# The last eight expert tiles: rows summed by TensorE in place of scatter and load

## The chip, the cores and the metric

The kernel runs on one core of a Trainium2 chip. The metric is device time in microseconds (us) of one launch, as the median of several runs. Beside it stands one profiled execution, with a record of most instructions and DMA transfers. PE is TensorE, DVE VectorE, ACT ScalarE, POOL GpSimd, SP SyncE.

## What is computed

A small language tower over 4 batches of 512 tokens, 128 channels, all float32: three embedding tables with a gate, a kernelised attention, a merged feed-forward layer, a gated linear attention, and last a mixture of experts, which the change works on. Cut to that:

```python
def _L1_ffn_ref(x, gate_w, w1, b1, w2, b2, ln_g, ln_b):      # x: (4, 512, 128), 8 experts, F = 512
    xf = layernorm(x, ln_g, ln_b).reshape(B * S, D)
    probs = jax.nn.softmax(xf @ gate_w, axis=-1)
    dispatch_w, expert_idx = jax.lax.top_k(probs, 2)
    combine = jnp.sum(one_hot(expert_idx, E) * dispatch_w[..., None], axis=1)
    out = jnp.zeros_like(xf)
    for e in range(E):
        y = jax.nn.gelu(xf @ w1[e] + b1[e], approximate=False) @ w2[e] + b2[e]
        out = out + combine[:, e:e + 1] * y
    return x + out.reshape(B, S, D)
```

Each token needs two of the eight experts, so there are 4096 pairs of token and expert (1024 per batch).

## The kernel before

The program is written by hand, engine by engine. Each engine runs a fixed list of turns (`ORDER`, lines 138 to 194). A turn such as K31.4 is section K, item 31, step 4. A section waits on semaphores and then issues its instructions, and an engine never passes a turn that waits. Sections T to H are the first layer, F and G the second attention, each per batch (G per quarter of a batch).

The experts go as follows. I (per batch) normalises the rows, takes the gate and the two best experts. R ranks each pair within its expert; POOL then deals the rows by indirect DMA into a table `xs` in DRAM, 512 KB and more per batch, grouped by expert (line 734, eight DMAs per batch). A dealt row has XW = 129 words: 128 channels and the row number in `yo`. Empty places in `xs` are filled beforehand with a number that is out of range (line 579, five DMAs from `ones`). Z0, Z1 and Z2 (DVE) work out which expert and which offset each tile of 128 rows has.

There are 39 tiles: 17 full ones out of batches 0 to 2 (phase 0), and 22 more when batch 3 is dealt. Per batch of tiles, X (SP, line 592) loads the tiles, and Q transposes them (PE, line 1018) and scales them (ACT). Per tile n:

- K.0, DVE (line 1744): copy the expert's w1, 128x512, into one of five buffers `w1s`.
- K.1, PE (line 1028): `K.up`, four products of 128x128x128. One float32 product leaves two records.
- K.2, ACT (line 1275): GELU, four activations.
- K.3, PE (line 1039): `K.down`, four products.
- K.4, DVE (line 1748): `K.y`, add the bias and write the result over the tile.
- W, POOL (line 742): scatter the tile's 128 rows by an indirect DMA into `yo`, at the row number that each carries.

At the end M (SP, line 606) loads the rows of a batch from `yo` into `yg`, 512 KB: M0 waits for all scatters of tiles below EARLY = 31, M3 (in two halves) for the rest too, because tiles from 31 on hold only rows of batch 3. Y multiplies by the two weights and adds to `h`: ACT (line 1284) scales the second expert's rows; DVE (lines 1758 and 1763) does two multiply-adds and one sum for each half of a batch. U (SP, line 622) stores `h`.

The orders end so before: PE `... K30.3 K31.3 K32.3 K34.1 K35.1 K33.3 K36.1 K37.1 K34.3 K35.3 K36.3 K38.1 K37.3 K38.3`; DVE `... K38.0 K33.4 K34.4 K35.4 K36.4 K37.4 K38.4 Y0.1 Y1.1 Y2.1 Y3.1`; ACT `... K37.2 K38.2 Y0.0 Y1.0 Y2.0 Y3.0`; POOL `... W31.0 W32.0 W22.0 W33.0 ... W38.0`.

Of the kernel before, what the change touches and what calls it, by code (L numbers as in the profile page):

```python
# [32 lines left out]
XW = D + 1  # L33
# [10 lines left out]
EARLY = 31  # L44
# [76 lines left out]
    "R.dve": ["m", "w"] + ["c%d" % t for t in range(T)] + ["rk", "at", "pk", "pr", "pi"],  # L121
# [12 lines left out]
    "Y.dve": ["a0", "a1", "h0", "a2", "a3", "h1"],  # L134
}
# [4 lines left out]
        "V5.0 V3.0 V4.0 V1.0 V7.0 V0.0 V6.0 V2.0 X0.0 X1.0 X3.0 X2.0 X4.0 X5.0 X6.0 X7.0 X10.0 X8.0 X9.0 M0.0 M1.0 "  # L140
        "M2.0 M3.0 M3.1 U0.0 U1.0 U2.0 U3.0 U3.1"),
    "pool": (
# [22 lines left out]
    "act": (  # L165
# [12 lines left out]
    "dve": (  # L178
# [18 lines left out]
def lm_tower(nc, a, out):  # L197
# [5 lines left out]
    with ctx:  # L203
# [49 lines left out]
        SIZE2 = 3056  # L253
# [12 lines left out]
        SIZE1 = 8604  # L266
# [82 lines left out]
        ids = sb("ids", [P, B, 2, T], I32)  # L349
# [41 lines left out]
        ones = w1s[0][:, 0:FILL_W]  # L391

# [40 lines left out]
        wq = sb("wq", [P, 4 * 512])  # L433
        wo1 = sb("wo1", [P, PAIRS, D])
# [97 lines left out]
        s_cap = ctx.enter_context(nc.semaphore("s_cap"))  # L532
        s_zero = ctx.enter_context(nc.semaphore("s_zero"))
# [18 lines left out]
        def _(sp):  # L552
# [22 lines left out]
            sp.wait_ge(s_qz, 1)  # L575
            part = xs.rearrange("r c -> (r c)").rearrange("(p k j) -> p k j", p=P, j=FILL_W)
            for i, n in enumerate(FILL):
                k = sum(FILL[:i])
                sp.dma_start(part[:, k:k + n, :], ones.unsqueeze(1).to_broadcast([P, n, FILL_W])).then_inc(s_zero, 16)

            def section_X(q, ph):
                f, j, m = BATCHES[q]
                for b in range(PHASES[f - 1][0] + 1 if f else 0, PHASES[f][0] + 1):
                    sp.wait_ge(s_deal[b], 16 * 2 * T)
                wait(sp, "Z%d.dve.oi" % (2 * f), 0)
                if FIRST[f] + j >= OWN:
                    wait(sp, "C.pe.kv", B - 1)
                else:
                    wait(sp, "T.peh.h", B - 1)
                for t in range(j, j + m):  # L590
                    at = sp.value_load(off[f][0:1, t:t + 1], min_val=0, max_val=E * CAP)
                    sp.dma_start(tiles(f, t, 1)[:, 0, :], xs[bass.ds(at, P), :]).then_inc(s_xg[q], 16)

            def section_M(b, ph):
                if b == 0:
                    for q in range(len(BATCHES)):
                        if FIRST[BATCHES[q][0]] + BATCHES[q][1] < EARLY:
                            sp.wait_ge(s_yo[q], 16 * BATCHES[q][2])
# [1255 lines left out]
```

## Time and profile before

| | us |
|---|---|
| median of 3 runs | 428.69 (427.77 to 431.25) |
| the profiled execution | 428.54 |
| its span, first to last instruction | 426.7 |
| K steps on PE, first to last | 309.85 to 414.48 |
| last sum on DVE ends | 424.49 |

The page of the profile gives busy time by engine, and the trace is read by engine in order of time, by stretch, and as the chain of waits that ended last. Matmul starts are recorded, their ends are modelled. A line of a timeline has the start, the time in all, engine, source line, operation, result and source, the count, and in brackets the idle time before with what ended it. "PEclk" is the TensorE clock that was granted (1.00 is 2.4 GHz, 0.50 is 1.2 GHz), as a mean of the stretch.

### The profile page before, as it was taken

Reading aid. Unit: us, or ns where it says so; the run is one execution under the profiler, and the core shown is the slowest. Engines: PE = TensorE matmul, PEld = TensorE weight load, DVE = VectorE, ACT = ScalarE, POOL = GpSimd, SP = SyncE. Lnnn points to the kernel's source line nnn. Section 1 sums busy time; section 2 is a strip of 40 time slices with the busy share of each in tenths; the row PEclk is TensorE's granted clock in tenths of the full one; section 3 lists DMA queues with packets and bytes.
Section 4 is the critical chain, followed back from the end, with each engine's and each line's share of the span. In section 5 each row is a group of like instructions: output and inputs, shape, how many; then the busy total and the mean of one; then the engine's idle time right before and its main releaser. Section 6 shows DMA issues by size and latency. Waiting matters only on the chain. (4 is left out here: it accounts for less than half of the span.)

```text
span 426.7 us, 8601 instructions
## 1 busy us (share of the span) xinstructions
PE 365.6 (86%) x2669; PEld 283.2 (66%) x2669; DVE 275.6 (65%) x879; ACT 212.9 (50%) x480; POOL 125.5 (29%) x135
## 2 busy tenths in 40 slices
PE   3997787899999999999999798685999396979970
PEld 2766674674579844796548675274898395969860
DVE  1676997698998658894899467973565522312236
ACT  1258585847784463434832146322194363645363
POOL 7861004111200102002032404524013525264561
PEclk9999999999999999999999799997899788897995
DMA  5699993000000000000460100001121122110045
GB/s 146 195 410 333 280 280 92 1 0 2 2 1 2 2 2 1 2 2 2 144 251 12 39 2 25 25 14 38 33 62 36 49 74 78 52 45 25 27 145 178
DMA packets 24116, 33.13 MB, mean 78 GB/s; under 512 B 4714, under 2 KB 18802, under 8 KB 23688
## 3 DMA queue, kind: packets, MB, share of 16 engines
q1 hardware_dynamic: 21032, 26.52, 20.5%
q0 software_dynamic: 3040, 6.06, 4.5%
q8 instruction: 23, 0.38, 0.4%
q14 instruction: 21, 0.17, 0.1%
HBM read 18.78 MB, written 14.24 MB: 77 GB/s over the span
## 5 line engine op out<-in xcount | busy, mean ns | idle before, releaser
L1275 ACT ACTIVATE ht<-bank,arena 128x128 f32<-128x128 f32 x156 | 43.7, 372 | 44.3 <-PE bank L1028 20.1
L1039 PE MATMUL bank<-big,ht 128*128 x312 | 45.8, 299 | 12.0 <-ACT ht L1275 6.7
L1039 PEld LDWEIGHTS bank<-big,ht 128*128 128x128 f32 x312 | 41.7, 210 | 14.9 <-issue 14.7
L734 POOL DMA_INDIRECT dealt<-xy,arena x32 | 32.3, 1008 | 54.3 <-DVE arena L1639 38.1
L742 POOL DMA_INDIRECT experts_out<-arena x27 | 27.0, 1001 | 34.8 <-DVE arena L1748 27.9
L934 PE MATMUL bank<-xT_f,wq 128*128 128x512 f32 x64 | 28.8, 595 | 0.4 <-DVE lb L1535 0.4
L724 POOL TENSOR_TENSOR arena<-arena 128x8 f32<-128x8 f32 x4 | 6.7, 1671 | 74.1 <-DVE arena L1563 68.9
L1549 DVE TENSOR_TENSOR arena<-bank,causal 128x512 f32<-128x512 f32 x32 | 20.2, 680 | 8.6 <-remote 8.2
L1744 DVE COPY w1s<-big 128x512 f32 x24 | 10.3, 433 | 21.2 <-PE bank L1028 11.1
L1528 DVE TENSOR_TENSOR_SCAN lb<-la 128x512 f32<-128x512 f32 x16 | 19.5, 1216 | 3.8 <-PE bank L971 1.9
L934 PEld LDWEIGHTS bank<-xT_f,wq 128*128 128x128 f32 x64 | 11.8, 190 | 14.6 <-issue 12.9
L1748 DVE TENSOR_TENSOR arena<-bank,b2e 128x128 f32<-128x128 f32 x27 | 7.5, 289 | 20.6 <-PE bank L1039 12.7
L1230 ACT ACTIVATE arena<-bank 128x512 f32<-128x512 f32 x16 | 9.4, 595 | 22.9 <-remote 10.5
L699 POOL TENSOR_TENSOR h<-h,lnw 128x512 f32<-128x512 f32 x4 | 5.1, 1272 | 53.4 <-DVE xn_d L1316 53.4
L979 PE MATMUL bank<-vv,arena 128*128 128x128 f32 x96 | 16.5, 313 | 4.1 <-issue 3.2
L963 PE MATMUL bank<-arena,vv 128*64 128x128 f32 x256 | 19.3, 293 | 0.8 <-issue 0.7
L1046 PEld LDWEIGHTS bank<-ident 128*128 128x128 f32 x144 | 18.6, 207 | 1.5 <-issue 1.0
L633 POOL DMA_INDIRECT arena<-in_tables,idx x16 | 17.4, 1086 | 4.9 <-issue 4.4
L1046 PE MATMUL bank<-ident 128*128 128x128 f32 x144 | 18.7, 290 | 0.0
L1028 PE MATMUL bank<-arena,w1s 128*128 128x128 f32 x136 | 17.7, 285 | 0.8 <-issue 0.8
L963 PEld LDWEIGHTS bank<-arena,vv 128*64 128x64 f32 x256 | 15.3, 146 | 4.1 <-issue 3.8
L947 PE MATMUL bank<-lb,la 64*128 64x128 f32 x256 | 18.0, 286 | 0.0
(304 smaller groups left out, 893.2 us busy)
## 6 DMA issues: line engine op xcount, KB each, us to landing
dealt<-w1s SPq DMA_DIRECT2D x3, 1741.5 KB, 16.4
big<-in_tv SPq DMA_DIRECT2D x2, 2048.0 KB
big<-in_ew SPq DMA_DIRECT2D x16, 256.0 KB, 5.9
dealt<-w1s SPq DMA_DIRECT2D x2, 1548.0 KB, 22.5
arena<-dealt SPq DMA_DIRECT2D x27, 64.5 KB, 1.8
wq<-in_wq SPq DMA_DIRECT2D x1, 1024.0 KB, 17.0
vv<-experts_out SPq DMA_DIRECT2D x2, 512.0 KB
out<-h SPq DMA_DIRECT2D x3, 256.0 KB, 3.6
```

Source lines behind the costliest of these rows:

```text
L633: pool.indirect_dma_start(e_in[b][:, t, :], None, a["tables"], bass.IndirectOffsetOnAxis(ap=idx[:, b * T + t:b * T + t + 1], axis=0)).then ...
L734: pool.indirect_dma_start(xs, bass.IndirectOffsetOnAxis(ap=goal[b][:, k, t:t + 1], axis=0), xy[b % 2][:, k, t, :], None).then_inc(s_deal[b ...
L742: pool.indirect_dma_start(yo, bass.IndirectOffsetOnAxis(ap=at[:, D:XW].bitcast(I32), axis=0), at[:, 0:D], None, bounds_check=2 * B * S - 1 ...
L934: did(pe.matmul(p[:], wq[:, at * 512 + j * P:at * 512 + (j + 1) * P], xT_f[:], start=True, stop=True), "F.peq.%s%d" % (name, j), b)
L947: last = pe.matmul(half[m][:, j * P:(j + 1) * P], kk[rows, j, tk], qq[rows, j, tk], start=True, stop=True)
L963: last = pe.matmul(p[m * HD1:(m + 1) * HD1, j * P:(j + 1) * P], vv[:, c, (2 * j + m) * HD1:(2 * j + m + 1) * HD1], sim[k][:, m, j, :], sta ...
L1028: last = pe.matmul(p[:, c * P:(c + 1) * P], w1s[n % WAYS][:, c * P:(c + 1) * P], tiles(g, j, 1)[:, 0, 0:D], start=True, stop=True)
L1039: last = pe.matmul(p[:, 0:D], hid[n % DEEP][:, c * P:(c + 1) * P], big[:, bass.ds(e * FF + (E * FF + c * D), D)], start=(c == 0), stop=(c ...
L1046: pe.matmul(bank[7][:, 0:P], ident[:], ident[:], start=True, stop=True)
L1275: last = act.activation(hid[n % DEEP][:, c * P:(c + 1) * P], of("K.up", n)[:, c * P:(c + 1) * P], ACT.Gelu, bias=eb1[:].rearrange("p e c - ...
L1528: did(dve.tensor_tensor_scan(lb[:, j, :], la[:, j, :], la[:, j, :], 0.0, ALU.add, ALU.bypass), "F.dves.sum%d" % j, b)
L1549: did(dve.tensor_tensor(sim[n % 2][:, m], of("G.qk%d" % m, n)[:].rearrange("p (a b) -> p a b", a=PAIRS), causal[:].unsqueeze(1).to_broadca ...
```

## The change

Rows that are dealt now carry three words more than the channels (XW = 131): the number in `yo`, a spot (the token's place within its batch, plus 2, as a float) and the gate's weight. For tiles from LATE = 31 on there is no scatter (W31 to W38 are gone). In their place, for each of these eight tiles: J.0 (DVE) makes a placing matrix of 128x512, which holds a row's weight at the column of its token and zero elsewhere; J.1 (PE) multiplies it with the tile's results, four products into `bank[7]`, summed over all eight tiles. J0.2 (DVE) adds `bank[7]` to `h` of batch 3, in two halves, after Y3. Batch 3's rows of `yo` that no scatter writes must be zero, so they are zeroed early by a DMA. All of M waits only for tiles below 31. A table `cols` (2 to 513 on every partition) is loaded ahead of X9. All order tables are new.

```diff
-XW = D + 1
+XW = D + 3
-EARLY = 31
+LATE = (B - 1) * 2 * S // P + E - 1
+SPOTS = 4
@@ orders; sp: ... X7.0 X9.0 X8.0 X10.0 M0.0 M1.0 M2.0 M3.0 U0.0 U1.0 U2.0 U3.0 U3.1
@@ pool: L3.0 L2.0 ... I3.1 W0.0 W1.0 W3.0 R3.3 ... W24.0 W2.0 W22.0 W25.0 W26.0 W27.0 W28.0 W29.0 W30.0
@@ pe
+        "K26.3 K27.3 K30.1 K31.1 K28.3 K32.1 K33.1 K29.3 K30.3 K34.1 K31.3 K35.1 K36.1 J0.1 K32.3 K33.3 K34.3 J1.1 "
+        "J2.1 J3.1 K37.1 K35.3 K36.3 K38.1 J4.1 J5.1 K37.3 K38.3 J6.1 J7.1"),
@@ act: ... K35.2 K36.2 K37.2 Y0.0 K38.2 Y1.0 Y2.0 Y3.0
@@ dve: T0.0 T0.2 T1.0 T1.2 A0.0 A0.4 B0.1 B0.3 B0.5 T2.0 B0.7 ... R2.2 G12.1 G13.1 Z0.0 G14.1 Z1.0 ...
@@ dve: ... R3.2 K9.0 K4.4 K5.4 K10.0 K11.0 Z2.0 K6.4 K12.0 ...
+        "K17.4 K18.4 K19.4 K26.0 K27.0 K28.0 K20.4 K29.0 K30.0 K21.4 K22.4 K23.4 K24.4 K31.0 J0.0 K32.0 J1.0 K25.4 "
+        "K33.0 J2.0 K26.4 K34.0 J3.0 K27.4 K35.0 K36.0 K28.4 K37.0 K38.0 K29.4 K30.4 K31.4 K32.4 K33.4 J4.0 K34.4 "
+        "J5.0 K35.4 J6.0 K36.4 J7.0 K37.4 K38.4 Y0.1 Y1.1 Y2.1 Y3.1 J0.2"),
@@ SP, filling the table
-            sp.wait_ge(s_qz, 1)
+            sp.wait_ge(s_qz, 2)
...
+            sp.dma_start(yo.rearrange("(b p x) d -> b p x d", b=B, p=P)[B - 1], zeros.unsqueeze(1).to_broadcast([P, 2 * T, D]))\
+              .then_inc(s_zero, 16)
@@ SP, section_X
+                if FIRST[f] + j == LATE:
...
+                    sp.dma_start(cols, row("cols", S)).then_inc(s_cols, 16)
@@ SP, section_M
-                if b == B - 1 and ph == 0:
-                    for q in range(len(BATCHES)):
-                        if FIRST[BATCHES[q][0]] + BATCHES[q][1] >= EARLY:
-                            sp.wait_ge(s_yo[q], 16 * BATCHES[q][2])
@@ PE
+            def section_J(i, ph):
+                n = LATE + i
+                g, j = OF_TILE[n]
...
+                wait(pe, "J.dve.place", i)
+                wait(pe, "K.dve2.y", n)
+                for t in range(T):
+                    last = pe.matmul(bank[7][:, t * P:(t + 1) * P], onto[i % SPOTS][:, t * P:(t + 1) * P],
+                                     tiles(g, j, 1)[:, 0, 0:D], start=(i == 0 and t == 0), stop=(n == TILES - 1),
+                                     skip_group_check=True)
+                did(last, "J.pe.sum", i)
@@ DVE
-                    did(dve.tensor_copy(xy[i][:, :, :, D:].bitcast(I32), ids[:, b].unsqueeze(3)), "I.dvei.id", b)
+                    did(dve.tensor_copy(xy[i][:, :, :, D:D + 2].bitcast(I32), ids[:, b]), "I.dvei.id", b)
+                    did(dve.tensor_copy(xy[i][:, :, :, D + 2], rt[:, 3, :, 0:2].rearrange("p t k -> p k t")), "R.dve.xw", b)
+            def section_J(i, ph):
+                if ph == 0:
...
+                    dve.wait_ge(s_xg[BATCH_OF[n]], 16 * BATCHES[BATCH_OF[n]][2])
+                    wait(dve, "J.pe.sum", i - SPOTS)
+                    at = tiles(g, j, 1)[:, 0, :]
+                    did(dve.tensor_scalar(onto[i % SPOTS], cols, at[:, D + 1:D + 2], at[:, D + 2:D + 3],
+                                          ALU.is_equal, ALU.mult), "J.dve.place", i)
+                if ph == 2:
+                    wait(dve, "J.pe.sum", TILES - 1 - LATE)
+                    wait(dve, "Y.dve.h1", B - 1)
...
+                        did(dve.tensor_tensor(hb[:, part], hb[:, part], bank[7][:, part], ALU.add), "J.dve2.h%d" % k, 0)
```

## Rows read from the trace of the kernel before

**Rows 1.** The page, part 1: busy time of each engine, share, instructions.
```profile
PE 365.6 (86%) x2669; PEld 283.2 (66%) x2669; DVE 275.6 (65%) x879; ACT 212.9 (50%) x480; POOL 125.5 (29%) x135
```

**Rows 2.** The chain of waits, 410 to 427: start, length, what.
```profile
415.47 0.98 POOL experts_out L742
...
416.76 2.26 DMA experts_out<-sq
...
419.09 3.08 DMA la<-experts_out
...
424.07 0.42 DVE h L1763
```

**Rows 3.** DVE in order of time, 414 to 427.
```profile
414.63 0.29 DVE L1748 TENSOR_TENSOR sq<-bank,b2e 128x128 f32<-128x128 f32 x1 [1.41 <-PE bank L1039]
414.84 0.60 DVE L1758 SCALAR_TENSOR_TENSOR h<-qkv,arena,h 128x128 f32<-128x128 f32 x2
...
418.16 0.42 DVE L1763 TENSOR_TENSOR h<-h,vv 128x256 f32<-128x256 f32 x1 [0.46 <-issue]
...
419.56 0.61 DVE L1758 SCALAR_TENSOR_TENSOR h<-vv,arena,h 128x128 f32<-128x128 f32 x2
...
420.61 0.61 DVE L1758 SCALAR_TENSOR_TENSOR h<-vv,arena,h 128x128 f32<-128x128 f32 x2
421.32 0.42 DVE L1763 TENSOR_TENSOR h<-h,vv 128x256 f32<-128x256 f32 x1
422.29 0.62 DVE L1758 SCALAR_TENSOR_TENSOR h<-la,arena,h 128x128 f32<-128x128 f32 x2 [0.54 <-DMA la<-experts_out]
```

**Rows 4.** By stretch: length, busy (records) per engine, PEclk, DMA share, GB/s.
```profile
329.00:340.00 11.00, 4.21 (x34) 3.62 (x32) 6.01 (x20) 2.66 (x10) 6.19 (x7) 0.79 0.14 45
...
357.00:366.00 9.00, 6.10 (x29) 5.76 (x30) 2.03 (x6) 4.54 (x16) 3.63 (x4) 0.63 0.25 72
...
379.00:390.00 11.00, 7.94 (x44) 7.48 (x44) 0.74 (x3) 5.44 (x15) 4.89 (x5) 0.69 0.11 36
...
398.84:406.00 7.16, 7.03 (x56) 6.47 (x56) 1.35 (x5) 3.44 (x14) 3.92 (x4) 1.00 0.05 14
406.00:414.92 8.92, 7.27 (x56) 6.55 (x56) 2.37 (x9) 5.74 (x21) 5.70 (x6) 1.00 0.42 132
```
The engines stand in the order PE, PE's weight loads, DVE, ACT, POOL.

**Rows 5.** PE in order of time, 398 to 416.
```profile
398.84 3.56 PE L1039 MATMUL bank<-big,ht 128*128 x24 [0.25 <-issue]
402.24 1.06 PE L1028 MATMUL bank<-fs,kab 128*128 128x128 f32 x8
403.13 1.06 PE L1028 MATMUL bank<-sq,w1s 128*128 128x128 f32 x8
...
406.53 1.13 PE L1028 MATMUL bank<-sq,w1s 128*128 128x128 f32 x8 [0.55 <-DVE w1s L1744]
...
413.33 1.15 PE L1039 MATMUL bank<-big,ht 128*128 x8 [0.55 <-ACT ht L1275]
```

**Rows 6.** Groups of DVE by form, K steps; the last from the page, part 5.
```profile
L1744 DVE COPY w1s<-big 128x512 f32 x21 | 9.0, 434 | 19.1 <-PE bank L1028 11.1 <-issue 4.0 <-remote 4.0
L1572 DVE TENSOR_SCALAR xy<-h,arena 128x256 f32<-128x256 f32 x4 | 1.4, 411 | 0.9 <-POOL arena L724 0.9
L1549 DVE TENSOR_TENSOR arena<-bank,causal 128x512 f32<-128x512 f32 x32 | 20.2, 680 | 8.6 <-remote 8.2
```

**Rows 7.** POOL in order of time, 393 to 398.
```profile
393.49 1.24 POOL L742 DMA_INDIRECT experts_out<-arena  x1 [0.30 <-issue]
...
396.56 0.98 POOL L742 DMA_INDIRECT experts_out<-u  x1 [0.30 <-issue]
```

**Rows 8.** SP's DMA issues in order of time, 405 to 427.
```profile
410.43 0.29 SPq L606 DMA_DIRECT2D qkv<-experts_out  x1
```

**Rows 9.** SP's fill of the table, and POOL's first dealing scatter.
```profile
35.54 17.99 SPq L579 DMA_DIRECT2D dealt<-w1s  x5
...
231.17 1.07 POOL L734 DMA_INDIRECT dealt<-xy,arena  x1 [7.72 <-issue]
```

More of the change, by code:

```diff
@@ L120 @@
     "I.actx": ["x%d" % t for t in range(T)],
-    "R.dve": ["m", "w"] + ["c%d" % t for t in range(T)] + ["rk", "at", "pk", "pr", "pi"],
+    "R.dve": ["m", "w", "xw"] + ["c%d" % t for t in range(T)] + ["rk", "at", "pk", "pr", "pi"],
     "Z0.dve": ["gt", "nt", "in", "ej", "er", "em", "ei", "de", "en", "eb", "eo", "ed", "oi", "ca", "cd"],
@@ L134 @@
     "Y.dve": ["a0", "a1", "h0", "a2", "a3", "h1"],
+    "J.dve": ["place"],
+    "J.dve2": ["h0", "h1"],
+    "J.pe": ["sum"],
 }
@@ L139 @@
     "sp": (
-        "V5.0 V3.0 V4.0 V1.0 V7.0 V0.0 V6.0 V2.0 X0.0 X1.0 X3.0 X2.0 X4.0 X5.0 X6.0 X7.0 X10.0 X8.0 X9.0 M0.0 M1.0 "
-        "M2.0 M3.0 M3.1 U0.0 U1.0 U2.0 U3.0 U3.1"),
+        "V1.0 V4.0 V3.0 V5.0 V6.0 V0.0 V2.0 V7.0 X0.0 X1.0 X3.0 X2.0 X4.0 X5.0 X6.0 X7.0 X9.0 X8.0 X10.0 M0.0 M1.0 "
+        "M2.0 M3.0 U0.0 U1.0 U2.0 U3.0 U3.1"),
     "pool": (
[22 rows of a table removed]
-    "act": (
[12 rows of a table removed]
-    "dve": (
[15 rows of a table removed]
[21 rows of a table added]
+    "act": (
[12 rows of a table added]
+    "dve": (
[15 rows of a table added]
 }
@@ L251, in carve @@
             return take
-        SIZE2 = 3056
+        SIZE2 = 3040
         arena2 = sb("arena2", [P, SIZE2])
@@ L264, in lm_tower @@
         ES = TABLES * DIM + TABLES
-        SIZE1 = 8604
+        SIZE1 = 8657
         arena1 = sb("arena1", [P, SIZE1])
@@ L348, in lm_tower @@
         xy = [sb("xy%d" % i, [P, 2, T, XW]) for i in range(2)]
-        ids = sb("ids", [P, B, 2, T], I32)
+        ids = sb("ids", [P, B, 2, T, 2], I32)
         xT_i = sb("xT_i", [P, S])
@@ L391, in lm_tower @@
         ones = w1s[0][:, 0:FILL_W]
+        zeros = w1s[1][:, 0:D]
+        onto = [x[:].rearrange("p a b c -> p (a b c)")[:, i * S:(i + 1) * S] for x in sim for i in range(2)]
         big = sb("big", [P, 2 * E * FF])
@@ L433, in lm_tower @@
         wq = sb("wq", [P, 4 * 512])
+        cols = wq[:, 0:S]
         wo1 = sb("wo1", [P, PAIRS, D])
@@ L532, in lm_tower @@
         s_cap = ctx.enter_context(nc.semaphore("s_cap"))
+        s_cols = ctx.enter_context(nc.semaphore("s_cols"))
         s_zero = ctx.enter_context(nc.semaphore("s_zero"))
@@ L589, in section_X @@
                     wait(sp, "T.peh.h", B - 1)
+                if FIRST[f] + j == LATE:
+                    wait(sp, "F.pea.a%d" % (PAIRS - 1), B - 1)
+                    wait(sp, "F.pev.v%d" % (T - 1), B - 1)
+                    wait(sp, "F.peq.k%d" % (PAIRS - 1), B - 1)
+                    sp.dma_start(cols, row("cols", S)).then_inc(s_cols, 16)
                 for t in range(j, j + m):
@@ L596, in section_M @@
                     for q in range(len(BATCHES)):
-                        if FIRST[BATCHES[q][0]] + BATCHES[q][1] < EARLY:
+                        if FIRST[BATCHES[q][0]] + BATCHES[q][1] < LATE:
                             sp.wait_ge(s_yo[q], 16 * BATCHES[q][2])
@@ L600, in section_M @@
                     wait(sp, "G.pe3.out", B * T - 1)
-                if b == B - 1 and ph == 0:
-                    for q in range(len(BATCHES)):
-                        if FIRST[BATCHES[q][0]] + BATCHES[q][1] >= EARLY:
-                            sp.wait_ge(s_yo[q], 16 * BATCHES[q][2])
-                part = slice(ph * T // 2, (ph + 1) * T // 2) if b == B - 1 else slice(0, T)
-                sp.dma_start(yg[b][:, part].rearrange("p t k c -> p (t k c)"),
-                             yo.rearrange("(b p t k) d -> b p t (k d)", b=B, p=P, k=2)[b][:, part].rearrange("p t x -> p (t x)"))\
-                  .then_inc(s_yg[b + ph], 16)
+                sp.dma_start(yg[b].rearrange("p t k c -> p (t k c)"),
+                             yo.rearrange("(b p x) d -> b p (x d)", b=B, p=P)[b]).then_inc(s_yg[b], 16)
             def section_V(e, ph):
@@ L619, in section_U @@
                 else:
-                    wait(sp, "Y.dve.h%d" % ph, b)
+                    wait(sp, "J.dve2.h%d" % ph, 0)
                     part = slice(ph * T // 2, (ph + 1) * T // 2)
@@ L673, in section_L @@
                     pool.memset(ones, 1.0).then_inc(s_qz, 1)
+                    pool.memset(zeros, 0.0).then_inc(s_qz, 1)
             def section_A(b, ph):
@@ L729, in section_R @@
                     if b == 0 and t == 0:
-                        pool.wait_ge(s_zero, 16 * len(FILL))
+                        pool.wait_ge(s_zero, 16 * (len(FILL) + 1))
                     wait(pool, "R.dve.pi", b)
@@ L742, in section_W @@
                 pool.indirect_dma_start(
-                    yo, bass.IndirectOffsetOnAxis(ap=at[:, D:XW].bitcast(I32), axis=0), at[:, 0:D], None,
+                    yo, bass.IndirectOffsetOnAxis(ap=at[:, D:D + 1].bitcast(I32), axis=0), at[:, 0:D], None,
                     bounds_check=2 * B * S - 1, oob_is_err=False).then_inc(s_yo[BATCH_OF[n]], 16)
@@ L1041, in section_K @@
                     did(last, "K.pe2.down", n)
+            def section_J(i, ph):
+                n = LATE + i
+                g, j = OF_TILE[n]
+                if i == 0:
+                    wait(pe, "S.act2.s", B * (T - 1) - 1)
+                wait(pe, "J.dve.place", i)
[5 more added lines that the diff above has]
+                did(last, "J.pe.sum", i)
             def section_N(n, ph):
@@ L1046, in section_N @@
                     pe.matmul(bank[7][:, 0:P], ident[:], ident[:], start=True, stop=True)
-            each("pe", {"N": section_N, "T": section_T, "A": section_A, "C": section_C, "O": section_O, "D": section_D,
+            each("pe", {"N": section_N, "J": section_J, "T": section_T, "A": section_A, "C": section_C, "O": section_O, "D": section_D,
                          "H": section_H, "E": section_E, "F": section_F, "G": section_G, "I": section_I, "R": section_R, "Q": section_Q, "K": section_K})
@@ L1282, in section_Y @@
                     if t % 2 == 0:
-                        act.wait_ge(s_yg[b + (t // 2 if b == B - 1 else 0)], 16)
+                        act.wait_ge(s_yg[b], 16)
                     did(act.activation(yg[b][:, t, 1, :], yg[b][:, t, 1, :], ACT.Copy, scale=wts[:, b * T + t, 1:2]),
@@ L1735, in section_K @@
                         dve.wait_ge(s_w3, 16 * 7)
-                        dve.wait_ge(s_zero, 16 * len(FILL))
+                        dve.wait_ge(s_zero, 16 * (len(FILL) + 1))
                     for k in range(E if n == 0 else 0):
@@ L1756, in section_Y @@
                     if t % 2 == 0:
-                        dve.wait_ge(s_yg[b + (t // 2 if b == B - 1 else 0)], 16)
+                        dve.wait_ge(s_yg[b], 16)
                     did(dve.scalar_tensor_tensor(hb[:, t, :], yg[b][:, t, 0, :], wts[:, b * T + t, 0:1], hb[:, t, :],
@@ L1764, in section_Y @@
                             "Y.dve.h%d" % (t // 2), b)
-            each("dve", {"T": section_T, "A": section_A, "B": section_B, "C": section_C, "O": section_O,
+            def section_J(i, ph):
+                if ph == 0:
+                    n = LATE + i
+                    g, j = OF_TILE[n]
+                    if i == 0:
+                        dve.wait_ge(s_cols, 16)
+                        wait(dve, "G.pe2.av", B * T - 1)
+                    dve.wait_ge(s_xg[BATCH_OF[n]], 16 * BATCHES[BATCH_OF[n]][2])
[6 more added lines that the diff above has]
+                    wait(dve, "Y.dve.h1", B - 1)
+                    hb = h[:, (B - 1) * T:B * T, :].rearrange("p t d -> p (t d)")
+                    for k in range(2):
+                        part = slice(k * S // 2, (k + 1) * S // 2)
+                        did(dve.tensor_tensor(hb[:, part], hb[:, part], bank[7][:, part], ALU.add), "J.dve2.h%d" % k, 0)
+            each("dve", {"J": section_J, "T": section_T, "A": section_A, "B": section_B, "C": section_C, "O": section_O,
                          "D": section_D, "H": section_H, "E": section_E, "F": section_F, "G": section_G,
@@ L1835, in lay @@
     a["ids"] = np.arange(2 * B * S, dtype=np.int32).reshape(B, P, T, 2).transpose(1, 0, 3, 2)
+    a["cols"] = np.arange(2, 2 + S, dtype=np.float32)
+    spots = np.broadcast_to(a["cols"].reshape(T, P).T[:, None, None, :], (P, B, 2, T))
+    a["ids"] = np.stack([a["ids"], np.ascontiguousarray(spots).view(np.int32)], axis=4)
     a["ew1"] = m["w1"].transpose(1, 0, 2)
```

90 rows, old and new, of the table ORDER are left out of this document.

## The prediction

> **What bounds the kernel now.** PE is busy for 86% of the span [rows 1], but that is an average over stages, and the change works in the last one. So I read the end first, then asked which engine sets it.
>
> The chain of waits [rows 2] shows the end as the change sees it. POOL issues the last scatters, the last one goes out at 416.76 and has landed 2.26 us later, the load of batch 3's rows takes 3.08 us more, and DVE's last sum ends at 424.49. Between the end of the last tile's `K.y` (414.92) and the first sum of batch 3 (422.29) lie 7.4 us of scatter and load. Read alone, that is the prize.
>
> DVE in order of time [rows 3] says otherwise. The reader is to see that DVE was not waiting: the sums of batch 0 start at 414.84, right behind the last `K.y`, and DVE works through batches 0 to 2 until 421.74. It idles 0.54 us, then sums batch 3. Half a batch takes 1.05 us (419.56 to 420.61), so four batches are 8.4 us. The scatter and the load run beside three of them. The end is therefore: the last `K.y`, plus four batches of sums, plus the store (424.49 to 426.7).
>
> What sets the last `K.y`? The table by stretch [rows 4] has PE busy for 7.03 of 7.16 us and 7.27 of 8.92 us in the last two stretches; PE in order of time [rows 5] runs from `K30.down` (398.84) to the end of `K38.down` (413.33 + 1.15 = 414.48) with few gaps. So PE sets the last `K.y`, and then DVE sets the end. POOL and the DMA queues set neither.
>
> **The change, part by part.** The sum is made against the profiled execution: span 426.7, time 428.54, 0.15 below the median 428.69.
>
> *Removed: eight scatters (W31 to W38) and the late load of batch 3.* They lie beside DVE's sums. The new DVE order still has K38.4 ahead of Y0.1 to Y3.1, so only DVE's idle time goes: 0.54 us before batch 3, and 0.46 us in batch 1 ahead of a sum that needs ScalarE's scaling, which will stand ready [rows 3]. From the start of the last `K.y` to the end of the last sum was 424.49 - 414.63 = 9.86 us. It becomes 0.21 (to the first sum, as now) + 8.4 + J0.2, two additions of 128x256 that must follow the last sum. One such sum takes 0.42 us [rows 3] and the second follows by about 0.35: 0.07 + 0.42 + 0.35 = 0.85. Total 9.46: gain 0.4, of which the two halves of the last store, now closer together, may cost 0.1. I take -0.3.
>
> *Added on PE: `J.sum`, four products of 128x128x128 for each of eight tiles.* The trace has no such line, but `K.up` has the same shape and count: eight records, 0.89 us from 402.24 to 403.13 [rows 5]. In the new PE order six of the eight (J0.1 to J5.1) stand before K38.3, two behind it, hidden under DVE's sums (8.4 us); without that cover they would cost 1.8. Count from the start of `K30.down` to the end of `K38.down`. Before: 9 downs and 5 ups, 14 x 0.89 = 12.5 us of work in 15.64 us, so 3.1 us lost. Two gaps of 0.55 us make 1.1 of it (one waits for DVE's copy of w1, one for ScalarE [rows 5]); most of the rest is spacing inside runs of downs (24 records in 3.56 us, not 2.67). After: 20 groups, 17.9 us. J1 to J3 stand before K37.1 and J4, J5 and K37.3 before K38.3, so the two gaps fill; the spacing stays, for downs still stand in runs: 17.9 + 2.0 = 19.9 us. Shift of the last `K.y`: +4.25 us. Bounds: nothing lost gives +2.3; all 3.1 lost, +5.35.
>
> *Added on DVE: eight `J.place`, 128x512 in SBUF.* A copy of that size takes 434 ns; a sum out of PSUM 680; a tensor_scalar with scalars read from memory took 411 ns for 256 columns [rows 6]. Nearest is between: 0.6 each, 4.8 us in all (3.5 to 5.4). Four stand among the copies for K31 to K35, and four among the last `K.y`s, where DVE is busy 1.35 of 7.16 and 2.37 of 8.92 us [rows 4]; PE's own J1 and J2 (1.8 us) cover the wait of J3 for the `K.y` behind J4.0. I take nothing; with that cover gone, at most one place per `J.sum`, 6 x 0.6 = 3.6.
>
> *Moved: the loads of yg.* Before, the first went out at 410.43 [rows 8], 4.2 us ahead of the last `K.y`, since W22 stood late in POOL's order. Now all four go once W30 has landed. From the end of K30.3 I count 0.45 to its `K.y`, two scatters in the queue ahead (2 x 1.28, a scatter and the gap behind it [rows 7]), 2.26 to land and 3.1 to load [rows 2]: 8.4 us. ScalarE's Y0.0 now stands ahead of K38.2 and waits for that load, with K38's GELU queued behind it and PE's K38.3 behind that. K38.1 ends fifteen groups, 13.4 us, after K30.3, so 5.0 us are spare. Cost nothing.
>
> *Wider rows, zeros for yo, cols.* The fill of the row table grows by 2/129 of five DMAs (43 x 128 pieces of 1548 B, 8.5 MB), 0.13 MB, and the zeros add 0.5 MB, early: those DMAs are issued from 35.54, and the first dealing scatter starts at 231.17 [rows 9]. SP has nothing urgent behind them. Hidden by well over 100 us. The extra copy R.xw (8 columns) and the wider ids are small operations on DVE, which is 65% busy [rows 1]. The gathers L2 and L3 swap places, so batch 2's table rows come up to four gathers later; at a scatter's spacing that is 5.1 us, in a stage where DVE has batches 0 and 1 to work on. Nothing, with the bounds of the next part.
>
> *New order tables for everything ahead.* The same instructions in another order. PE's work doesn't change. What can is PE's large losses among the K steps [rows 4]: 329 to 340 (34 records, 3.8 us of work in 11), 357 to 366 (29, 3.2 in 9), 379 to 390 (44, 4.9 in 11): 7.2, 5.8 and 6.1 us. In each PE stands idle and then runs partly at 1.2 GHz (mean granted clock 0.79, 0.63, 0.69). The new tables don't touch what surrounds them in kind: POOL still scatters there. One window fewer is -6, one more is +6; I take 0.
>
> Sum: 428.5 - 0.3 + 4.25 = **432.4 us**.
>
> **The rivals.**
>
> *A, windows of lost PE time go away (the faster side).* One mechanism: the three windows above lie where POOL sends scatters (6.19, 3.63 and 4.89 us of them [rows 4]), and another order could spread those. For it: Z0 and Z1 run earlier, Z2 behind fewer K steps. Against: POOL carries 31 of 39 scatters still, and keeps the order of deal and scatter, so the runs stay. One window fewer gives 426.4; two, 420.4. Faster by 1% (under 424.3) needs 8.1 us, more than any one window.
>
> *B, one window more.* PE gets 64 more records of products, as many weight loads, and more waits on DVE (J waits for both the place and the `K.y`). A new idle stretch with its half clock costs about 6: 438.4.
>
> *C, J runs in time that PE loses anyway.* In the last 15.64 us PE loses 3.1, and POOL's run of scatters now stops at W30. If all of it goes, the shift is 2.3: 430.5. Against: most of that loss is spacing between downs, which stay.
>
> *D, yg comes late and holds K38 on ScalarE.* Beside copies of w1 a scatter took 1.24 us, not 0.98 [rows 7], so four places near W27 to W30 cost the queue about 1 us; if four loads at once made the first half as long again, that is 1.5 more. Of the 5.0 us spare 2.5 remain. If it is overdrawn by 3 us: 435.4. The Trainium skill, SBUF — State Buffer, section "Who interferes with whom", says that a VectorE copy or tensor_scalar may hold a port pair shared with GpSimd for its whole length, and the other then waits; by it (an estimate) four places would hold the scatters up by their full length. These rows show only the 0.26 us per scatter.
>
> **How the numbers follow.** The forecast has 0.48, from 430 to 434.5 with the bounds of J's shift: of it 0.28 within 1%, 0.20 slower. A: 0.25, of it two windows 0.14 (faster), one 0.11 (same). B: 0.16 (slower). C: 0.07 (same). D: 0.04 (slower). About 1% is what a measurement of this kernel can tell from no change: 424.4 to 433.0. That makes faster 0.14, same 0.46, slower 0.40. The range leaves out A's two windows and the end of B beyond one: 424.5 to 439. The likeliest case's own range is 430 to 434.5.
>
> **What would show it.** Right: DVE busy without a gap from the last `K.y` through J0.2 in about 9.5 us; K30.3 to K38.3 about 20 us on PE, with eight groups of eight records of `J.sum` at 0.89; the loads of yg done before Y0.1. Wrong: the last `K.y` no later than 414.9 counted from the same K30.3 (C), or K30.3 itself off by 6 us or more (A, B), to be seen as one PE window fewer or more; ScalarE idle before Y0.0 with K38.2 behind it (D). If sums of Y0 to Y3 ran before the last `K.y`, the whole account of the tail would be wrong.

## The result and the profile after

| | before | after |
|---|---|---|
| median, same batch of runs | 430.39 us | 425.68 us (423.78 to 427.73) |
| ratio | | 0.9907, 95% interval 0.9882 to 0.9931 |
| profiled execution, its span | 428.54, 426.7 us | 425.52, 423.7 us |
| A: `K0.up` to `K30.down`, PE | 89.00 us | 83.89 us |
| B: start of `K30.down` to end of `K38.down`, PE | 15.64 us | 18.03 us |
| C: from there to the end of the span | 12.21 us | 12.43 us |

The kernel became 0.9% faster. 432.4 was forecast; the time lies inside the range, on the other side of before. A, B and C are used below for every kernel. A holds the same 64 groups of products in both sets of orders; `K0.up` starts at 309.85 before and 309.34 after. So A gave 5.1 us, B took 2.4, C took 0.2.

The tail first. DVE in order of time, of the kernel after (L1771 is `K.y`, L1781 and L1786 are the sums, L1799 is `J.place`, L1807 is J0.2):

```profile
407.16 0.54 DVE L1799 TENSOR_SCALAR arena<-wq,sq 128x512 f32<-128x512 f32 x1
410.87 0.29 DVE L1771 TENSOR_TENSOR sq<-bank,b2e 128x128 f32<-128x128 f32 x1 [3.18 <-PE bank L1048]
411.41 0.29 DVE L1771 TENSOR_TENSOR sq<-bank,b2e 128x128 f32<-128x128 f32 x1 [0.25 <-PE bank L1048]
411.62 0.60 DVE L1781 SCALAR_TENSOR_TENSOR h<-qkv,arena,h 128x128 f32<-128x128 f32 x2
412.33 0.42 DVE L1786 TENSOR_TENSOR h<-h,qkv 128x256 f32<-128x256 f32 x1
...
419.71 0.42 DVE L1786 TENSOR_TENSOR h<-h,la 128x256 f32<-128x256 f32 x1
420.24 0.75 DVE L1807 TENSOR_TENSOR h<-h,bank 128x256 f32<-128x256 f32 x2
```

It answers to [rows 3]: the two idle times are gone and the sums stand without a gap. From the last `K.y` to the last sum it is 420.99 - 411.41 = 9.58 us, where 9.86 stood before. The store behind it takes 2.7 us and not 2.2, so the tail as a whole is no shorter. The eight scatters and the late load were covered, and taking them away gave nothing.

PE in order of time, after, answers to [rows 5] (L1037 up, L1048 down, L1060 `J.sum`):

```profile
398.60 2.84 PE L1048 MATMUL bank<-big,ht 128*128 x24
401.28 2.84 PE L1060 MATMUL bank<-fs,arena 128*128 128x128 f32 x24
403.96 1.06 PE L1037 MATMUL bank<-sq,w1s 128*128 128x128 f32 x8
404.85 1.95 PE L1048 MATMUL bank<-big,ht 128*128 x16
406.64 1.06 PE L1037 MATMUL bank<-sq,lnu 128*128 128x128 f32 x8
407.53 1.95 PE L1060 MATMUL bank<-sq,arena 128*128 128x128 f32 x16
```

No line has idle time before it, and each group of eight records takes 0.89 us from start to start, the downs too: 24 records in 401.28 - 398.60 = 2.68 us, where [rows 5] has 402.24 - 398.84 = 3.40 (the 3.56 of its line runs to a modelled end). B is 18.03 us for 20 groups, 0.9 each, so nothing is lost.

What remains is what PE loses in A. By stretch, after (columns as in [rows 4]):

```profile
330.00:345.00 15.00, 8.98 (x47) 8.07 (x46) 5.31 (x18) 6.08 (x20) 8.39 (x9) 0.66 0.21 63
345.00:366.00 21.00, 18.37 (x161) 17.81 (x160) 6.29 (x19) 12.46 (x41) 8.28 (x9) 1.00 0.35 89
366.00:393.00 27.00, 24.09 (x192) 23.06 (x191) 9.79 (x26) 15.37 (x51) 13.35 (x14) 0.94 0.12 36
393.00:411.00 18.00, 18.00 (x164) 18.00 (x162) 4.66 (x14) 10.03 (x37) 2.00 (x3) 1.00 0.34 120
```

The worst window of [rows 4] is still there, at 330 to 345 with a mean granted clock of 0.66. Two others became smaller. In PE's order of time the longest gaps sit at K7.down (332), K18.down (361) and K29.up (380).

### The profile page after: what moved, and what is told of

Read it like the earlier page. It is cut to its first block and busy times, and to the rows that moved or that the text cites. A ratio compares the mean times of both kernels' runs of the same rounds, so it can differ in the third digit from the quotient of the medians.

```text
span 423.7 us, 8744 instructions
## 1 busy us (share of the span) xinstructions
PE 368.4 (87%) x2733; PEld 287.2 (68%) x2733; DVE 284.8 (67%) x893; ACT 214.2 (51%) x480; POOL 119.3 (28%) x128
## 5 line engine op out<-in xcount | busy, mean ns | idle before, releaser
L1048 PE MATMUL bank<-big,ht 128*128 x312 | 45.5, 296 | 8.9 <-issue 6.1
L1048 PEld LDWEIGHTS bank<-big,ht 128*128 128x128 f32 x312 | 41.5, 208 | 11.4 <-issue 11.4
L743 POOL DMA_INDIRECT dealt<-xy,arena x32 | 31.3, 980 | 56.3 <-DVE arena L1662 39.4
L995 PE MATMUL bank<-wo,arena 128*128 128x128 f32 x128 | 18.6, 302 | 6.1 <-ACT arena L1252 6.1
L995 PEld LDWEIGHTS bank<-wo,arena 128*128 128x128 f32 x128 | 17.5, 214 | 8.3 <-ACT arena L1252 6.3
L1771 DVE TENSOR_TENSOR arena<-bank,b2e 128x128 f32<-128x128 f32 x27 | 7.3, 288 | 20.2 <-remote 9.7
L1256 ACT ACTIVATE arena<-bank 128x512 f32<-128x512 f32 x12 | 7.1, 596 | 26.9 <-PE bank L988 16.7
L1252 ACT ACTIVATE arena<-bank 128x512 f32<-128x512 f32 x16 | 9.5, 596 | 20.5 <-PE bank L980 9.1
L1037 PE MATMUL bank<-arena,w1s 128*128 128x128 f32 x136 | 17.6, 278 | 0.9 <-DVE h L1576 0.8
L972 PEld LDWEIGHTS bank<-arena,vv 128*64 128x64 f32 x256 | 14.0, 137 | 6.1 <-issue 5.3
```

The lines of the kernel that those rows point to most:

```text
L743: pool.indirect_dma_start(xs, bass.IndirectOffsetOnAxis(ap=goal[b][:, k, t:t + 1], axis=0), xy[b % 2][:, k, t, :], None).then_inc(s_deal[b ...
L972: last = pe.matmul(p[m * HD1:(m + 1) * HD1, j * P:(j + 1) * P], vv[:, c, (2 * j + m) * HD1:(2 * j + m + 1) * HD1], sim[k][:, m, j, :], sta ...
L995: last = pe.matmul(p[:, 0:D], oc[k][:, j, :], wo1[:, j, :], start=(j == 0), stop=(j == PAIRS - 1))
L1037: last = pe.matmul(p[:, c * P:(c + 1) * P], w1s[n % WAYS][:, c * P:(c + 1) * P], tiles(g, j, 1)[:, 0, 0:D], start=True, stop=True)
L1048: last = pe.matmul(p[:, 0:D], hid[n % DEEP][:, c * P:(c + 1) * P], big[:, bass.ds(e * FF + (E * FF + c * D), D)], start=(c == 0), stop=(c ...
```

## The experiments

Each row of the table is one profiled execution; the ratio is to the kernel before in the same batch. K0.up is where the experts start on PE. It moves by several us between executions of one order (309.85 and 316.80 for the kernel before), which is why A, B and C are compared and not the span.

| kernel | ratio (95%) | K0.up | A | B | C |
|---|---|---|---|---|---|
| before, run again | one run | 316.80 | 84.33 | 19.38 | 12.19 |
| after, run again | 0.9889 (0.9832 to 0.9946) | 310.48 | 83.72 | 18.03 | 12.47 |
| orders alone | 0.9823 (0.9782 to 0.9864) | 312.74 | 83.31 | 16.29 | 11.17 |
| expert orders alone | 0.9889 (0.9849 to 0.9930) | 314.85 | 83.23 | 16.49 | 11.53 |
| layer orders alone | 0.9994 (0.9961 to 1.0027) | 312.06 | 85.30 | 17.92 | 11.82 |
| placing alone | 1.0016 (0.9984 to 1.0047) | 313.87 | 83.15 | 20.04 | 12.45 |
| after, scatters back | 0.9898 (0.9846 to 0.9950) | 311.50 | 85.41 | 18.03 | 12.56 |
| after, sums sooner | 0.9791 (0.9754 to 0.9829) | 310.90 | 85.98 | 18.03 | 7.49 |
| after, no scatter | 0.9576 (0.9526 to 0.9627) | 311.33 | 70.86 | 18.03 | 12.58 |
| before, spaced | 0.9731 (0.9661 to 0.9801) | 310.69 | 71.31 | 13.48 | 20.83 |
| orders, spaced | 0.9606 (0.9566 to 0.9647) | 310.53 | 69.59 | 16.00 | 12.88 |
| after, spaced | 0.9623 (0.9586 to 0.9660) | 308.40 | 70.01 | 18.03 | 12.26 |
| sums sooner, results spaced | 0.9557 (0.9506 to 0.9608) | 311.64 | 73.80 | 18.47 | 7.29 |
| sums sooner, all spaced | 0.9484 (0.9434 to 0.9534) | 310.61 | 70.26 | 19.77 | 7.26 |
| sums sooner, half the pause | 0.9570 (0.9525 to 0.9615) | 311.44 | 68.60 | 19.15 | 7.41 |

"PE's loss" below is the time between the starts of two turns, less 0.89 us per group of four products and 0.11 per record of any other turn.

### The two halves of the change apart

**Orders alone**: the kernel before with the new order tables, without J and with all its scatters.

```diff
-pool ... W22.0 W33.0 W34.0 ... W38.0          (old tables)
+pool ... W29.0 W30.0 W31.0 W32.0 ... W38.0    (new tables)
-pe   ... K36.1 J0.1 K32.3 ... K38.3 J6.1 J7.1
+pe   ... K36.1 K32.3 ... K38.3
```

> The kernel before with the new order tables alone: no placing, the eight late scatters and the late load of batch 3 kept. Theory O (the gain comes from the new orders ahead of K30): K30.down starts near 393 as in the changed kernel, five to six us sooner than before, the last K.y is near 409 for want of J, and the time is 421 to 425, no slower than the changed kernel. Rival J (the gain comes from what replaces scatter and load): K30.down stays near 399 and the time is that of before, 428 to 432.

**Placing alone**: the kernel after with the old tables, J put in by hand at like places.

```diff
+pe   ... K34.1 K35.1 J0.1 K33.3 K36.1 J1.1 K37.1 K34.3 K35.3 K36.3 J2.1 J3.1 K38.1 J4.1 J5.1 K37.3 K38.3 J6.1 J7.1
-pool ... W31.0 ... W38.0
```

> The changed kernel's code with the order tables of before, J put in by hand: J0 behind K35.up, J1 behind K36.up, J2 and J3 behind K36.down, J4 and J5 behind K38.up, J6 and J7 last. Theory O: K30.down at about 399, then 18 to 20 us to the end of K38.down, so the last K.y comes 2.5 to 4 us later than before and the time is 431 to 435. Rival J: the time is near 426, as in the changed kernel.

The orders alone gain 1.8%; their time came as expected (424.59), `K30.down` and the last `K.y` later than expected (396.04 and 412.48). The placing alone gains nothing (1.0016, the interval holds 1). With the new orders the placing costs: 0.9907 against 0.9823 (the repeat of the kernel after, 0.9889, overlaps the latter's interval). The table shows where: B 18.03 against 16.29, C 12.43 against 11.17, 3.0 us in all.

Without J, B takes 16.29 us for 14 groups of 0.89, so 3.8 are lost. PE in order of time, orders alone (L1044 is down, L1033 up):

```profile
404.08 1.95 PE L1044 MATMUL bank<-big,ht 128*128 x16
405.87 1.06 PE L1033 MATMUL bank<-sq,lnu 128*128 128x128 f32 x8
406.76 1.06 PE L1044 MATMUL bank<-big,ht 128*128 x8
410.78 1.55 PE L1044 MATMUL bank<-big,ht 128*128 x8 [2.96 <-ACT ht L1280]
```

K38.down waits 2.96 us for its GELU. The GELU itself had to wait: DVE and ScalarE in order of time, orders alone (L1753 is `K.y` of K36 and K37, L1280 the GELU of K38):

```profile
409.38 0.49 DVE L1753 TENSOR_TENSOR sq<-bank,b2e 128x128 f32<-128x128 f32 x2 [3.80 <-PE bank L1044]
409.48 1.14 ACT L1280 ACTIVATE ht<-bank,arena 128x128 f32<-128x128 f32 x4 [2.79 <-remote]
```

By PE's records K36.down ends at 406.03 and K38.up at 406.93. The two engines that need them stand idle until 3.35 and 2.55 us later, so PE's results came late without a gap in its records. Beside them POOL issued four scatters in a row (403.51 to 407.36) and the loads of yg ran. In the kernel after, the same loads run (DMA share 1.01 from 402 to 404) without a scatter beside them, and K37's GELU starts 0.14 us after the end of its `K.up` (405.16, 405.02). There J4 and J5 also stand in that place. So the six groups of J that stand in B, 5.4 us of PE, cost it 1.7 us; the next run asks how much of that is owed to the scatters that are gone.

**Scatters back**: does J fill PE's waits, or did the losses leave because the scatters did? The kernel after, with W31 to W38 issued as before, into a table that nobody reads.

```diff
-    yo, bass.IndirectOffsetOnAxis(...)
+    yo if n < LATE else yz, bass.IndirectOffsetOnAxis(...)
```

> The changed kernel, and POOL sends the eight scatters W31 to W38 all the same, into a table that nobody reads (work is added, the output is as it should be). It asks why PE loses nothing from K30.down to K38.down in the changed kernel (18.0 us for 20 groups). Theory P (PE was slowed by POOL's scatters beside it): that stretch grows to 19.5 us or more and the time by 1.5 us or more. Rival Q (PE lost time to waits on DVE and ScalarE, and J fills them): the stretch stays within 0.4 us of 18.0 and the time within 1 us of the changed kernel.

B is 18.03 us again, to the hundredth, with eight scatters beside it, and the kernel's ratio, 0.9898, is that of the kernel after within the intervals. So with the new orders these scatters cost nothing beside J. They never came more than three in a row here (404.55, 405.82, 407.11), though, where the orders alone had four. That J would fill the wait behind a longer run isn't shown.

**Which orders**: expert orders alone keep the old tables up to the last quarters of G and take the new ones from there; layer orders alone the other way round; no J in either.

> The kernel before with the new orders from the last attention turns and the first expert turn on (PE from G12, DVE from G12.1, ScalarE from G12.3, POOL from I3.1, SP from X0) and the old orders ahead of that; no placing. The new orders alone gave 0.982. Theory K (the gain lies in the order of the expert steps): 0.980 to 0.988 of before. Rival A (it lies ahead, in the layers): 0.995 to 1.003.

> The other half: the new orders ahead of the expert stage and the old ones in it; no placing. Theory K: 0.994 to 1.003 of before. Rival A: 0.980 to 0.988. If the two halves add up, the product with the run of the expert orders is 0.982 within the intervals.

The layers' half is worth nothing (0.9994), the experts' half 1.1%. From `K0.up` to the end of `K38.down` (A + B) the two kernels with the new expert orders take 99.6 and 99.7 us; the three with the old ones (before, its repeat, layer orders) 104.6, 103.7 and 103.2. C is 0.3 to 1.0 us shorter as well. That carries 4 to 6 us, some 1.0 to 1.4%. The rest of the 1.8% is not placed. It may lie ahead: `K0.up` stands at 309.85 to 316.80 in the five profiles with the old layer orders and at 308.40 to 312.74 in the twelve with the new ones; but the layer orders alone gained nothing.

> The kernel before once more, to see whether the three stretches in which PE lost 6 to 7 us each belong to the order or to the execution. Theory F (fixed by the order): the same losses at the same turns (near K9, K15 and K25 to K27), K0.up to K30.down 89 us within 1.5. Rival V (they vary from one execution to the next): at least one of them is gone or elsewhere and that stretch differs by 3 us or more.

> The changed kernel once more, beside the others on one chip. 0.988 to 0.993 of before as first measured; PE loses nothing from K30.down to K38.down (within 0.3 us), and its losses ahead of that are at the same turns (K7.down, K18.down, K29.up) if the order fixes them.

The repeats say how far one profile goes: in the kernel after, PE's losses come back at the same turns (K7.down, K18.down, K29.up). In the kernel before, the 2.9 us at K7.down are gone, so A is 89.00 in one execution and 84.33 in another, and B 15.64 and 19.38. With the old expert orders and no pause A is 83.15 to 89.00 in four profiles, with the new ones and their scatters 83.23 to 85.98 in six. The 5.1 us that A gave and the 2.4 that B took in the first pair are therefore in part this one execution of the kernel before.

### What PE's losses are

**No scatter**: the kernel after without W0 to W30, with all of `yo` zeroed and the loads of yg waiting for `K.y`. Its output lacks those results.

```diff
-pool ... I3.1 W0.0 W1.0 W3.0 R3.3 R3.4 R3.5 R3.6 W4.0 ... W30.0
+pool ... I3.1 R3.3 R3.4 R3.5 R3.6
```

> The changed kernel without any scatter of expert results (W0 to W30 left out, yo zeroed as a whole early, M waits for the K.y instead), so the output lacks those results. In the changed kernel K11.up (342.92) to K30.down (393.24) takes 50.3 us for some 41 us of PE work at full clock. Theory S (POOL's runs of scatters are what holds PE up): the stretch falls to 44 us or less and the time by 5 us or more against the changed kernel. Rival W (PE waits on its own: turns in order, register loads, instruction supply): the stretch stays at 48 us or more, the time within 2 us.

By stretch, no scatter:

```profile
345.00:366.00 21.00, 21.00 (x191) 21.00 (x190) 7.88 (x23) 14.33 (x49) 0.00 (x0) 1.00 0.29 69
366.00:382.00 16.00, 16.00 (x146) 16.00 (x146) 7.81 (x21) 11.75 (x39) 0.00 (x0) 1.00 0.01 3
```

PE is busy for all of it, where the same 21 us of the kernel after hold 161 records and not 191. A falls by 13 us. What PE still loses, some 7 us, lies at 332 to 341, beside the last of the eight deals of batch 3 and just behind them.

So POOL's indirect transfers hold PE up. Which ones? In the order of time POOL issues them one behind the other every 1.26 to 1.31 us when work is there. Most losses stand beside or just behind four or more that follow so. Shorter runs show little, but not nothing: in the kernel before 24 records take 410.83 - 407.50 = 3.33 us, and not 2.68, beside three scatters (406.24 to 408.87). PE in order of time, after, inside the longest run:

```profile
332.02 0.27 PE L1048 MATMUL bank<-big,ht 128*128 x1 [1.15 <-issue]
333.44 0.60 PE L1048 MATMUL bank<-big,ht 128*128 x2 [1.15 <-issue]
334.88 0.60 PE L1048 MATMUL bank<-big,ht 128*128 x2 [0.83 <-issue]
336.34 0.55 PE L1048 MATMUL bank<-big,ht 128*128 x1 [0.86 <-issue]
```

and POOL in order of time, after:

```profile
332.56 0.97 POOL L743 DMA_INDIRECT dealt<-xy,arena  x1 [0.30 <-issue]
333.84 0.97 POOL L743 DMA_INDIRECT dealt<-xy,arena  x1 [0.30 <-issue]
335.11 0.99 POOL L751 DMA_INDIRECT experts_out<-arena  x1 [0.30 <-issue]
336.41 1.00 POOL L751 DMA_INDIRECT experts_out<-arena  x1 [0.30 <-issue]
```

One or two records pass every 1.42 to 1.46 us, and the idle time is put down to "issue": PE waits for nothing that the profile shows.

**Spaced**: if the close succession matters, a pause should help. After each scatter of results and each deal of batch 3, POOL fills a scratch row (128x512, 0.56 us) and waits for the fill before it. It adds work to POOL and takes none from it.

```diff
+            def pace(n):
+                if paced[0]:
+                    pool.wait_ge(s_pace, paced[0])
+                pool.memset(tvb1[:, 0:n], 0.0).then_inc(s_pace, 1)
+                paced[0] += 1
...
                     bounds_check=2 * B * S - 1, oob_is_err=False).then_inc(s_yo[BATCH_OF[n]], 16)
+                pace(512)
```

> The kernel before with a pause on POOL after each scatter of results and each deal of batch 3: a memset of 128x512, 0.56 us, that waits for the one before it; the scatters then come every 1.9 us or more and not every 1.28. Theory S2 (PE is held up by scatters that follow one another without a gap): PE's losses up to K30.down fall from 22 to 27 us to 15 or less, and the time by 1% or more. Rival S3 (each scatter costs PE its share, whatever the spacing): the losses stay above 20 us and the time within 0.5%, or worse for the later landings.

The kernel before with this pause and nothing else is 0.9731. By stretch, before spaced:

```profile
329.00:340.00 11.00, 10.23 (x92) 10.04 (x91) 9.35 (x24) 8.44 (x30) 9.98 (x14) 1.00 0.11 36
```

This is the stretch that opens [rows 4]: 92 records where 34 passed, and the clock at 1.00 where it was 0.79, because PE no longer falls idle. POOL's own busy time there rose from 6.19 to 9.98 us. PE's loss up to `K30.down` falls from 26 to 8 us, and `K38.down` ends at 395.47 and not 414.49. B is 13.48 us, without J and with all its scatters, and the three downs that open it (K30 to K32, as in [rows 5]) take 384.67 - 381.99 = 2.68 us where they took 3.40. PE in order of time, before spaced:

```profile
381.99 2.84 PE L1052 MATMUL bank<-big,ht 128*128 x24
```

Of the 19 us the span keeps 10.4 (426.7 to 416.3), since C grows to 20.83. The chain of waits, before spaced:

```profile
404.47 1.07 POOL experts_out L754
405.54 0.54 POOL tvb L733
406.25 2.11 DMA experts_out<-sq
408.43 3.30 DMA la<-experts_out
```

POOL, at 1.69 us per scatter, is now the bound, and the last scatter and load that the forecast found covered [rows 2] have become the path.

**Sums sooner**: before the last `K.y`, DVE and ScalarE had time. The kernel after with Y0.1 to Y2.1 ahead of K35.4, K37.4 and K38.4.

```diff
-act K37.2 Y0.0 K38.2 Y1.0 Y2.0 Y3.0
+act Y0.0 K37.2 Y1.0 K38.2 Y2.0 Y3.0
-dve J5.0 K35.4 J6.0 K36.4 J7.0 K37.4 K38.4 Y0.1 Y1.1 Y2.1 Y3.1 J0.2
+dve J5.0 Y0.1 K35.4 J6.0 K36.4 J7.0 Y1.1 K37.4 Y2.1 K38.4 Y3.1 J0.2
```

> The changed kernel with the sums moved: DVE's Y0 ahead of K35.y, Y1 ahead of K37.y, Y2 ahead of K38.y; ScalarE's Y0 ahead of K37's GELU and Y1 ahead of K38's. In the changed kernel DVE idles 3.06 and 3.18 us between its last K.y results and 8.4 us of sums follow the last one. If the last K.y and then DVE set the end, three of four batches leave the tail: last K.y within 1.5 us of 411.4, then 2.1 + 0.9 us, and the time falls by 4 to 5.5 us to 420 to 422. Rival: the rows of batch 0 come later than 403, ScalarE and DVE wait with K37 and K35.y behind them, PE's J4 waits, and the gain is under 2 us.

C falls from 12.4 to 7.49 us and the ratio to 0.9791, 1.2% below the kernel after. The 4.9 us are what was expected; the time, 423.81, lies above the expected 420 to 422. With no late scatter to wait for, only batch 3's sum must follow the last tile. What the same move would give the kernel before, with its late scatters, was not tried.

**Both together**, first with the pause after results only, then after the deals too, then with half the pause (128x256).

> The kernel with the sums sooner (0.979 of before) and the same pause after each scatter of results, none after the deals. Theory S2: PE's losses from K11 on, some 10 us, fall to 4 or less, those beside the deals (some 12 us) stay: ratio 0.960 to 0.970. Rival S3: losses as without the pause, ratio 0.977 to 0.985, as W30 lands later and holds the loads of yg.

> The same with the pause after the eight deals of batch 3 too. Theory S2: the 10 us that PE loses beside the deals fall to 4 or less as well, ratio 0.945 to 0.960, unless the tiles of batch 3 then come late (deals end 4.5 us later) and PE waits at Q5. Rival S3: no better than with the pause on results alone.

> The kernel with the sums sooner and half the pause (128x256) after scatters and deals. If the spacing counts and 1.4 to 1.5 us is enough, PE's losses stay near the 10 us of the full pause, POOL is done some 5 us sooner, and the ratio is 0.938 to 0.947; if PE needs the longer gap, losses of 15 us or more and a ratio of 0.957 or above.

The pause after results takes the part from K11.up to `K30.down` to 41.9 us (50.3 after, 41.2 without any scatter); the losses beside the deals (K7.down 4.0 us, K8.down 3.8) stay until the deals are spaced too. The ratio, 0.9557, is better than the 0.960 to 0.970 expected. All spaced is the fastest kernel of this study: 0.9484, 5.2% below before. POOL is then busy from 324 to 388 without a stop, and the loads of yg behind it hold DVE's first sums:

```profile
385.63 0.97 POOL experts_out L768
387.32 2.09 DMA experts_out<-u
389.61 4.24 DMA qkv<-experts_out
393.94 0.58 ACT qkv L1324 x2
```

(The chain of waits, all spaced.) Half the pause shows how little is needed. POOL in order of time, half the pause:

```profile
329.23 0.97 POOL L758 DMA_INDIRECT dealt<-xy,arena  x1 [0.17 <-issue]
330.20 0.33 POOL L747 MEMSET tvb<- 128x256 f32 x1
330.70 1.01 POOL L758 DMA_INDIRECT dealt<-xy,arena  x1 [0.17 <-issue]
```

At 1.47 us from deal to deal (1.54 in the middle of all) A is 68.60 us, as short as at 1.69, and at 1.28 it is 83 to 89. The expected time missed, though (0.957 against 0.938 to 0.947): the profiled execution, 408.14 us, is the fastest, others take up to 412.86, and no trace shows what those wait for.

**The disputed terms without the losses**: the orders alone with all pauses, and the kernel after with all pauses.

> The kernel before with all new order tables and no sums on PE (0.982 of before without pauses), with the pause after each scatter of results and each deal of batch 3. Theory T (the new orders gain because PE, DVE and POOL meet the runs of scatters differently, so less is lost beside them): with the pauses the losses of PE up to K30.down are as small as with the old orders and the pauses (some 10 us), nothing is left for the orders to gain, and the ratio is 0.968 to 0.979, within 0.5% of the 0.973 of the old orders. Rival U (the new orders need less time whatever POOL does): the gain of 1.8% stays, ratio 0.951 to 0.960.

> The changed kernel with the same pauses. What the sums on PE are worth where PE is not held up: without them the old orders with pauses end PE's last down turn at 395.5 and wait 21 us for eight late scatters and the loads behind them. If the sums on PE save that, the ratio is 0.950 to 0.962, some 1.5% below the same orders without them; if they cost as much as they did without pauses (0.85%), it is 0.980 or more.

Spaced, the new orders still lead the old ones, 0.9606 against 0.9731: neither 0.968 to 0.979 nor 0.951 to 0.960, nearer the second. A differs by 1.7 us (69.59, 71.31) and B by 2.5 the other way (16.00, 13.48); the bulk is C (12.88, 20.83). The chain of waits, orders spaced:

```profile
398.98 0.54 POOL tvb L738
399.69 2.12 DMA experts_out<-sq
401.88 2.54 DMA la<-experts_out
```

Its last scatter goes out 6.6 us sooner (399.69, 406.25), because the new orders send three results (W0, W1, W3) from 316 to 324, ahead of the deals of batch 3, and the old ones none: with a pause those are 5.1 us of POOL's queue. So of the orders' gain without pauses, the part in A shrinks with PE's losses and 1.7 us of it remains; how much of the 1.8% was the one or the other is not settled. The sums on PE are worth nothing either way here: 0.9623 against 0.9606, intervals overlapping.

## Why the prediction was wrong

**The tail: right.** 9.46 us were forecast from the last `K.y` to the last sum, 9.58 measured, with no gap on DVE. Only the store behind it costs 0.5 more and not 0.1. That DVE, and not the scatter and load, set the end was right, and with it that the headline of the change buys nothing: placing alone is 1.0016.

**The work of `J.sum` and `J.place`: right.** 0.89 us a group; 0.54 us a place against 0.6, hidden. yg was early enough: the last scatter starts at 395.90, and DVE's first sum does not wait.

**"The spacing stays, for downs still stand in runs", 2.0 us: wrong.** In the kernel after B lost nothing, so the last `K.y` moved by +2.4 against the first profile and not by +4.25, as rival C (given 0.07) had it. [rows 5] showed 24 records of downs in 3.56 us, and that was read as a property of downs. It belongs to POOL's scatters in close succession beside them: in the kernel before with pauses, the same three downs take 2.68. The sum also stood on one profile, whose B of 15.64 was short: the repeat has 19.38. That is why the placing alone costs no time although its B is the 19.9 of the forecast (20.04): its A + B, 103.18, is no longer than the 103.2 to 104.6 of the old orders without J.

**"New order tables for everything ahead ... I take 0": wrong, and it turned the sign.** Measured alone they are -1.8%, more than the whole change, and with J in both kernels 0.9907 against 1.0016. Rival A named a mechanism, PE's idle windows beside POOL's transfers, at one window (-6) or two; `K30.down` came 5.6 us earlier in the first pair of profiles. That windows beside POOL's transfers are PE's loss is shown by the pauses; that the new orders gain by them is so in part at most, as A of the old orders varies as much from run to run. The "against" of rival A failed: POOL does keep 31 scatters, but not their runs. Before, six follow at 351, four at 375 and five at 391; after, three at 351, four at 357 and 365, five at 376, and from 384 on one or two. By the trace the sum reads 428.5 + 0.2 (C) + 2.4 (B) - 5.1 (A) - 0.5 (`K0.up`) = 425.5, the profiled time; the repeats put less than 5.1 into A and less than 2.4 into B.

**The chances.** A and C were priced as rivals to each other, and no case had both, though nothing keeps them from coming together. That the time fell between 424.5 and 439 is owed to the room left for the rivals: the likeliest case, 430 to 434.5, missed by two terms, both on the same side.

## What to carry to other kernels

An end with a scatter and a load in it gains nothing by losing them while another engine works through the same time: first move that engine's work forward (here 1.2% by moving five turns), then ask. New order tables are a change of their own and need a price of their own. Where TensorE idles for no reason that the profile names, look at what POOL issues beside it: 0.4 us more from one indirect transfer to the next, by a fill that waits for the fill before it, was worth 2.7% to the kernel before. And count a sum against more than one profile: a stretch cut out of a single execution can be several us off.

## What was not expected of the hardware

A run of indirect transfers issued by POOL every 1.26 to 1.31 us holds TensorE up: 13 us of A and more, as both leaving the scatters out (83.89 to 70.86) and spacing the transfers (89.00 and 84.33 to 71.31) show. With all of them 1.47 us apart or more most of it is gone: up to `K30.down` PE loses 6 to 9 us and not 20 to 26. The stalls also bring the granted clock down (means of 0.63 to 0.79 in the windows of [rows 4] and after), so each costs more than its idle time. PE's results can also come late without any gap in its records, to be seen only in the engines that wait for them (2.55 and 3.35 us in the orders alone). In the rule of the Trainium skill, SBUF — State Buffer, section "Who interferes with whom", PE never waits on another engine for SBUF's ports. The 1.15 us gaps above show PE stopped beside POOL's transfers all the same: either the rule doesn't hold here, or what they share is not those ports. No run tells the two apart. Nor does one tell whether a bare wait would do what the fill with its wait does.
